# Graph attention stage: the sums of the weights as a column of the attention products, products of 256 and 258 columns, and VectorE work reordered

**Profile.** How to read it: one execution, slowest core, us unless ns; L and a number is a source line. 1 busy time by engine, 2 the same in 40 slices (tenths; PEclk the granted TensorE clock), 3 DMA queues, 4 the chain that set the end, 5 groups by cost and what they waited for, 6 DMA issues and landing times.

```text
span 956.0 us, 14967 instructions
## 1 busy us (share of the span) xinstructions
PE 944.3 (99%) x5293; PEld 843.6 (88%) x5293; DVE 704.3 (74%) x1322; ACT 498.9 (52%) x833; POOL 6.9 (1%) x24
## 2 busy tenths in 40 slices
PE   9999999999999999999999999999999999999998
PEld 8888888888888888888888888888888888888886
DVE  8998757777767767777677867777777777786774
ACT  7575545545555545555545555545555545555542
POOL 1000100000000000000000000000000000000000
PEclk9999999999999999999999999999999999999999
DMA  6200073222223232222222222232223222222301
GB/s 168 58 1 1 23 169 94 88 89 71 80 72 88 88 88 69 79 71 88 88 88 68 80 72 88 88 88 68 78 73 88 88 88 69 74 77 88 88 22 54
DMA packets 54781, 74.04 MB, mean 77 GB/s; under 512 B 3212, under 2 KB 36108, under 8 KB 54629
## 3 DMA queue, kind: packets, MB, share of 16 engines
q1 hardware_dynamic: 54704, 73.65, 26.0%
q10 hardware_dynamic: 50, 0.05, 0.0%
HBM read 72.41 MB, written 1.28 MB: 77 GB/s over the span
## 4 chain that ended last, share of the span: by engine, by line
PE 92%; DVE 4%; DMA 3%; ACT 1%; issue 0%; SPq 0%; DVEq 0%
PE y_ps L1048 15%; PE y_ps L1049 15%; PE y_ps L1050 15%; PE r_ps L1048 14%; PE r_ps L1050 14%; PE r_ps L1049 13%; PE y_ps L1062 2%; DMA w_raw<-in_w 1%; DMA acc<-in_x 1%; DVE oh_src L662 1%; PE y_ps L1145 1%; DVE oh_dst L666 1%; PE r_ps L1153 1%; PE y_ps L1148 1%; PE y_ps L1146 1%
## 5 line engine op out<-in xcount | busy, mean ns | idle before, releaser
L1048 PE MATMUL y_ps<-w_hi,h_hi 128*125 128x512 f32 x640 | 252.0, 394 | 0.0
L1049 PE MATMUL y_ps<-w_lo,h_hi 128*125 128x512 f32 x640 | 251.8, 393 | 0.0
L1050 PE MATMUL y_ps<-w_hi,h_lo 128*125 128x512 f32 x640 | 251.4, 393 | 0.0
L905 DVE TENSOR_TENSOR h_lo<-g,h_hi 128x314 fp32r<-128x314 f32 (+1 forms) x192 | 114.1, 595 | 143.6 <-ACT h_hi L514 143.6
L1050 PEld LDWEIGHTS y_ps<-w_hi,h_lo 128*125 128x125 f32 x640 | 118.5, 185 | 29.9
L1048 PEld LDWEIGHTS y_ps<-w_hi,h_hi 128*125 128x125 f32 x640 | 118.8, 186 | 9.5
L1049 PEld LDWEIGHTS y_ps<-w_lo,h_hi 128*125 128x125 f32 x640 | 118.5, 185 | 9.3
L1050 PE MATMUL r_ps<-s_hi,wt_lo 128*128 128x314 f32 x372 | 115.1, 309 | 0.0
L1048 PE MATMUL r_ps<-s_hi,wt_hi 128*128 128x314 f32 x372 | 114.5, 308 | 0.5 <-DVE u L983 0.5
L1049 PE MATMUL r_ps<-s_lo,wt_hi 128*128 128x314 f32 x372 | 114.0, 306 | 0.0
L610 ACT ACTIVATE g<-z,b_now 128x314 f32<-128x314 f32 x62 | 34.6, 559 | 146.0 <-DVE z L1005 146.0
(11 more groups left out here) (157 smaller groups left out, 1570.7 us busy)
## 6 DMA issues: line engine op xcount, KB each, us to landing
w_raw<-in_w SPq DMA_DIRECT2D x128, 512.0 KB, 3.6
b_all<-in_b SPq DMA_DIRECT2D x1, 1920.0 KB
acc<-in_x SPq DMA_DIRECT2D x1, 1200.0 KB
out_x<-acc SPq DMA_DIRECT2D x5, 240.0 KB
xt_raw<-in_w_gnn SPq DMA_DIRECT2D x1, 1024.0 KB, 11.9
xn<-in_a_vec SPq DMA_DIRECT2D x2, 240.0 KB
xn<-in_b_w SPq DMA_DIRECT2D x1, 240.0 KB
b_all<-in_b SPq DMA_DIRECT2D x1, 80.0 KB
```

What stands on the lines that cost most here:

```text
L905: dve.tensor_tensor(h_lo[q % 2][:, tile, cols], g[:, tile, cols], h_hi[q % 2][:, tile, cols].bitcast(F32), ALU.subtract).then_inc(h_ready, 1)
L1048: pe.matmul(out_ap, lhs[0], rhs[0], start=start, stop=False, skip_group_check=onto)
L1049: pe.matmul(out_ap, lhs[0], rhs[1], start=False, stop=False, skip_group_check=onto)
L1050: return pe.matmul(out_ap, lhs[1], rhs[0], start=False, stop=stop, skip_group_check=onto)
```

**Timings so far.**

| | us |
|---|---|
| median of 3 runs | 959.6 (958.29 to 960.0) |
| the profiled execution | 957.84, its span 956.0 |
| TensorE busy in the span | 944.3 (99%) |
| VectorE busy in the span | 704.3 (74%) |
| ScalarE busy in the span | 498.9 (52%) |
| stretch 60 to 70 us: TensorE, VectorE, ScalarE busy | 8.14, 10.00, 9.80 |
| stretch 70 to 82 us | 10.48, 9.98, 9.86 |
| stretch 82 to 97 us | 14.99, 12.24, 3.80 |
| stretch 99 to 108 us | 8.49, 7.77, 5.26 |
| stretch 126 to 142 us | 16.00, 6.36, 5.85 |

**Reference program.**

```python
def _L0_gnn_ref(nodes, edge_index, W, b_w, a, b_a):      # 625 nodes, 10000 edges
    h = nodes @ W + b_w                                   # 625 x 512
    s_dst = h @ a[:D_OUT]
    s_src = h @ a[D_OUT:]
    e = leaky_relu(s_dst[dst] + s_src[src] + b_a, negative_slope=0.2)
    w = exp(e)
    denom = segment_sum(w, dst, num_segments=N)
    alpha = w / denom[dst]
    return segment_sum(alpha[:, None] * h[src], dst, num_segments=N)

x = x + _L0_gnn_ref(layernorm(x), ...)
x = x + _L0_ffn_ref(layernorm(x)[None], ...)[0]           # router tree and 8 experts 512 -> 2048 -> 512, gelu
```

**Change tried.** The hidden rows get two more columns: 1.0 in the high part and 0.0 in the low part. Each attention product is now two, of 256 and of 258 columns, in PSUM regions of different banks; the first column after the 512 holds the sum of the weights, and the separate sum products are gone. The denominator of a block is read out of that region behind its last product, by a maximum with the smallest normal number and a reciprocal, and the addition to x is in two parts. The weights are computed with one exponential: VectorE takes max(s_dst + s_src + b, 0), ScalarE takes exp(0.8 * that + 0.2 * (s_src + b)); the factor exp(0.2 * s_dst) of a target is left out, since it cancels in the division. The five exponentials follow the last one-hot step. Five more one-hot rows go from VectorE to ScalarE (`ACT_ROWS`). Four of the six low parts of the first expert's weights, and two small router operations, are at other places in VectorE's list. Waits of the router and of the first output products on `y_added`, and the places of the transposes of blocks 1 and 2 in TensorE's list, change with the PSUM regions.

Left out here are the hunks that only declare buffers and semaphores.

```diff
@@ -42,6 +42,9 @@
 EPS = 1e-5
 SLOPE = 0.2
 FLT_MAX = 3.4028234663852886e38
+FLT_MIN = 1.1754943508222875e-38
+DA = 256
+DB = D - DA + 2
 
 EDGES = 10000
 EC = EDGES // TB
@@ -53,12 +56,12 @@
 STEP = 4
 OH_STEPS = 3
 GROUPS = (7, 7, 6)
-ACT_ROWS = (1, 1, 2, 2, 2, 1, 1, 0, 0) + (1,) * 6 + (2,) * 4 + (0,)
+ACT_ROWS = (1, 1, 2, 2, 2, 1, 1, 0, 0) + (1,) + (2,) * 9 + (0,)
 WARM_UP = 9
 WIDE = 120
 PARTS = (slice(0, WIDE), slice(WIDE, TB))
 B2_STEP = 3
-CONSTS = 8
+CONSTS = 7
 assert sum(GROUPS) * STEP == EC and max(GROUPS) * STEP * TB < FIELD
@@ -267,6 +266,10 @@
         FRONT_HI = [wb_hi[s][:, 2 * t:2 * t + 2, :, :] for s in range(2) for t in range(2)] + [w2_hi[0][:, t, :] for t in range(2)]
         FRONT_LO = [wb_lo[s][:, 2 * t:2 * t + 2, :, :] for s in range(2) for t in range(2)] + [w2_lo[0][:, t, :] for t in range(2)]
 
+        AGG = ((y_ps[0:TB, 0, 0:DA], r_ps[0:TB, 1, 0:DB]), (y_ps[0:TB, 1, 0:DA], r_ps[0:TB, 0, 0:DB]),
+               (y_ps[0:TB, 2, 0:DA], r_ps[0:TB, 2, 0:DB]), (y_ps[0:TB, 3, 0:DA], y_ps[0:TB, 4, 0:DB]),
+               (y_ps[0:TB, 0, 0:DA], y_ps[0:TB, 1, 0:DB]))
+
         block = ctx.enter_context(nc.Block())
 
         @block.sync
@@ -344,7 +346,6 @@
             pool.affine_select(out=ident[:], in_=ident[:], compare_op=ALU.not_equal, fill=1.0, base=0,
                                pattern=[[-1, P]], channel_multiplier=1).then_inc(consts_ready, 1)
             pool.memset(minus_half[:], -0.5).then_inc(consts_ready, 1)
-            pool.memset(ones_f[:], 1.0).then_inc(consts_ready, 1)
             pool.memset(xt_hi[:, :, N:NT].bitcast(F32), 0.0).then_inc(consts_ready, 1)
             pool.memset(xt_lo[:, :, N:NT].bitcast(F32), 0.0).then_inc(consts_ready, 1)
             pool.memset(xt_raw[:, :, N:NT], 0.0).then_inc(consts_ready, 1)
@@ -354,6 +355,8 @@
 
             pool.wait_ge(ve_ready, 1)
             pool.tensor_tensor(rstd[:], var_eps[:], minus_half[:], ALU.pow).then_inc(rstd_ready, 1)
+            pool.memset(hg_hi[:, :, D:].bitcast(F32), 1.0).then_inc(sum_column_ready, 1)
+            pool.memset(hg_lo[:, :, D:].bitcast(F32), 0.0).then_inc(sum_column_ready, 1)
 
             for b in range(NB):
                 pool.wait_ge(ve_ready, 2 + b)
@@ -427,15 +430,13 @@
 
             def h_hi_part(b):
                 act.wait_ge(hg_ready, b + 1)
-                act.activation(hg_hi[:, b, :], h[:, b % 2, :], ACT.Copy).then_inc(hg_hi_ready, 1)
+                act.activation(hg_hi[:, b, 0:D], h[:, b % 2, :], ACT.Copy).then_inc(hg_hi_ready, 1)
 
             def exponentials(jb):
 
-                act.activation(ex_lin[:, jb, :], s_bc[:], ACT.Exp, bias=s_src_b[:, jb:jb + 1]).then_inc(ex_ready, 1)
-                if jb >= 2:
-                    act.wait_ge(ex_max, jb - 1)
-                act.activation(ex_sl[:, jb % 2, :], s_bc[:], ACT.Exp, bias=s_src_s[:, jb:jb + 1],
-                               scale=SLOPE).then_inc(ex_ready, 1)
+                act.wait_ge(relu_ready, jb + 1)
+                act.activation(ex_lin[:, jb, :], ex_lin[:, jb, :], ACT.Exp, bias=s_src_s[:, jb:jb + 1],
+                               scale=1.0 - SLOPE).then_inc(ex_ready, 1)
 
 
             act.wait_ge(iota_ready, 1)
@@ -474,13 +475,10 @@
             for jb in range(NB):
                 take_counts(1, jb)
             far(16)
-            act.wait_ge(sbc_copied, 2)
+            far(17)
+            far(18)
             act.wait_ge(scores_ready, 1)
-            exponentials(0)
-            far(17)
-            exponentials(1)
-            far(18)
-            for jb in range(2, NB):
+            for jb in range(NB):
                 exponentials(jb)
             for jb in range(NB - 1):
                 take_counts(2, jb)
@@ -702,6 +700,12 @@
                                              accum_out=s[:, b:b + 1]).then_inc(score_ready, 1)
                     dve.wait_ge(score_ready, 2 * b + half + 1)
 
+            def front_lo(*pieces):
+                for m in pieces:
+                    dve.wait_ge(front_hi_ready, m + 1)
+                    dve.tensor_tensor(FRONT_LO[m], FRONT_RAW[m], FRONT_HI[m].bitcast(F32),
+                                      ALU.subtract).then_inc(front_ready, 1)
+
             def graph_weight_lo(k):
                 dve.wait_ge(wg_hi_ready, k + 1)
                 dve.tensor_tensor(wg_lo[:, k, :], wg_raw[:, k, :], wg_hi[:, k, :].bitcast(F32),
@@ -709,12 +713,13 @@
 
             def graph_hidden_lo(b):
                 dve.wait_ge(hg_hi_ready, b + 1)
-                dve.tensor_tensor(hg_lo[:, b, :], h[:, b % 2, :], hg_hi[:, b, :].bitcast(F32),
+                dve.tensor_tensor(hg_lo[:, b, 0:D], h[:, b % 2, :], hg_hi[:, b, 0:D].bitcast(F32),
                                   ALU.subtract).then_inc(hg_lo_ready, 1)
 
-            def exp_max(jb):
-                dve.wait_ge(ex_ready, 2 * jb + 2)
-                dve.tensor_tensor(ex_lin[:, jb, :], ex_lin[:, jb, :], ex_sl[:, jb % 2, :], ALU.max).then_inc(ex_max, 1)
+            def positive_part(jb):
+
+                dve.tensor_scalar(ex_lin[:, jb, :], s_bc[:], s_src_b[:, jb:jb + 1], 0.0, ALU.add,
+                                  ALU.max).then_inc(relu_ready, 1)
 
 
             dve.wait_ge(edges_in, 32)
@@ -761,10 +766,7 @@
             transposed_lo(3)
             transposed_lo(4)
             one_hot_step(9)
-            for m in range(FRONT_PIECES):
-                dve.wait_ge(front_hi_ready, m + 1)
-                dve.tensor_tensor(FRONT_LO[m], FRONT_RAW[m], FRONT_HI[m].bitcast(F32),
-                                  ALU.subtract).then_inc(front_ready, 1)
+            front_lo(0, 1)
             dve.wait_ge(vec_in, 112)
             for b in range(NB):
                 scores(b)
@@ -783,14 +785,15 @@
                 add_upper(1, jb)
             one_hot_step(16)
             one_hot_step(17)
-            exp_max(0)
             one_hot_step(18)
-            exp_max(1)
             one_hot_step(19)
-            exp_max(2)
+            dve.wait_ge(sbc_copied, 2)
+            for jb in range(NB):
+                positive_part(jb)
 
             def weights(jb):
 
+                dve.wait_ge(ex_ready, jb + 1)
                 dve.wait_ge(up_added, NB + jb + 1)
                 dve.wait_ge(dn_added, 2 * NB + jb + 1)
                 w = ex_lin[:, jb, :].rearrange("p (f n) -> p f n", f=2)
@@ -801,6 +804,10 @@
                 dve.tensor_tensor(attn_lo[:, jb, :], ex_lin[:, jb, :], attn_hi[:, jb, :].bitcast(F32),
                                   ALU.subtract).then_inc(attn_lo_ready, 1)
 
+            dve.wait_ge(ffn_vec_in, 48)
+            dve.tensor_scalar(rb_neg[:], rb_col[:], -1.0, None, ALU.mult).then_inc(rb_ready, 1)
+            dve.wait_ge(rt_hi_ready, 1)
+            dve.tensor_tensor(rwt_lo[:], rwt[:], rwt_hi[:].bitcast(F32), ALU.subtract).then_inc(rt_ready, 1)
             add_lower(2, 0)
             add_upper(2, 0)
             for jb in range(NB):
@@ -812,18 +819,13 @@
                     add_lower(2, jb + 1)
                     add_upper(2, jb + 1)
                 weights(jb)
-                if jb in (1, 2):
-                    exp_max(jb + 2)
             weights_lo(NB - 1)
-
-            dve.wait_ge(ffn_vec_in, 48)
-            dve.tensor_scalar(rb_neg[:], rb_col[:], -1.0, None, ALU.mult).then_inc(rb_ready, 1)
-            dve.wait_ge(rt_hi_ready, 1)
-            dve.tensor_tensor(rwt_lo[:], rwt[:], rwt_hi[:].bitcast(F32), ALU.subtract).then_inc(rt_ready, 1)
 
             def second_layernorm(b):
                 dve.wait_ge(agg_done, b + 1)
-                dve.scalar_tensor_tensor(acc[:, b, :], y_ps[0:TB, b, :], rden[:, b:b + 1], acc[:, b, :],
+                first, second = AGG[b]
+                dve.scalar_tensor_tensor(acc[:, b, 0:DA], first, rden[:, b:b + 1], acc[:, b, 0:DA], ALU.mult, ALU.add)
+                dve.scalar_tensor_tensor(acc[:, b, DA:D], second[:, 0:D - DA], rden[:, b:b + 1], acc[:, b, DA:D],
                                          ALU.mult, ALU.add).then_inc(y_added, 1)
                 dve.wait_ge(y_added, b + 1)
                 layernorm_stats(b)
@@ -834,26 +836,25 @@
             def denominators(first, last):
 
                 blocks = slice(first, last)
-                dve.wait_ge(den_read, last)
-                dve.scalar_tensor_tensor(den_safe[:, blocks], den[:, blocks], 0.0, den[:, blocks],
-                                         ALU.is_equal, ALU.add).then_inc(dve_seq, 1)
-                dve.wait_ge(dve_seq, landed())
+                for b in range(first, last):
+                    dve.wait_ge(agg_done, b + 1)
+                    dve.tensor_scalar(den_safe[:, b:b + 1], AGG[b][1][:, D - DA:D - DA + 1], FLT_MIN, None,
+                                      ALU.max).then_inc(dve_seq, 1)
+                    landed()
+                dve.wait_ge(dve_seq, seq[0])
                 dve.reciprocal(rden[:, blocks], den_safe[:, blocks]).then_inc(dve_seq, 1)
                 dve.wait_ge(dve_seq, landed())
 
-            for b in range(3):
```

(77 more changed lines are left out.)

**Predicted.** TensorE bounds almost everywhere, VectorE and ScalarE the attention pace. About 0.7 us won by 97 us, 0.4 or more given back, 0.2 to 0.5 kept; 0.8 taken: 959.6 - 0.8 = 958.8 us, range 956.4 to 960.8.

**Effect.** Change in run time: -0.14%.

The changed kernel took 958.27 us (median of 22 executions, 957.33 to 959.28), the kernel before 959.7 us beside it (22 executions, 958.03 to 961.11). The ratio is 0.9986, 95% interval 0.998 to 0.9992: 0.8 to 1.9 us faster. The medians are not the whole of it. Executions of both kernels fall in two groups. After: 12 up to 958.41 us with 957.7, 10 from 958.58 us with 958.9. So the lower group won 0.6 us and the upper one 1.1 us, and the median before lay in its upper group while the median after lies in its lower one. The groups go with TensorE's mean granted clock: after the change the five executions at 0.999 took 957.3 to 957.8 us, and all ten of the upper group had 0.998 or less; but so had seven of the lower group.

The account below looks back on a forecast made before the run.

Parts of the forecast that it names:

- the best chance on a change within 0.2%: Whole kernel: chance 0.62 of a time within 0.2%, against 0.28 faster and 0.10 slower.
- The pace of the source blocks: Attention source blocks: VectorE and ScalarE set the pace, 3.13 us per block, so TensorE waits where it used to sum.
- The count stage: Count stage: waits of 1.52 and about 1 us end; first weights stay about 81 us; last-count wait saves 0.4 us.
- What is won at 97 us: End of the source blocks: missing last-count wait and summing before the last block win about 0.7 us by 97 us.
- The price on VectorE: Layer norms: four denominator steps of about 0.4 us each, against one before, and split additions give back 0.4 us or more.
- how block 4 gets its lead: Chain of block 4 to the router: comes 0.2 to 0.5 us earlier, after the price on VectorE.
- The split products: Attention products on TensorE: splitting 75 products of 0.23 us in two adds 0.01 us each, 0.75 us in all.
- I take 0.8 us in all: Whole kernel: a total gain of 0.8 us, 959.6 - 0.8 = 958.8 us.

**Why the prediction was right, and what it left out.**

The forecast was 958.8 us, 0.8 us faster, with a range of 956.4 to 960.8 and the best chance on a change within 0.2%. Measured were 958.27 us and 0.9986 of the time before (0.998 to 0.9992), 1.3 us. The range held and so did the chance. Of the reasons, those about the path were right in the main; but the path gives only 0.3 to 0.4 us in the traces, and the larger part of the gain comes from TensorE's clock, which the prediction didn't mention. That 958.8 us came so near is partly luck.

**The pace of the source blocks, right.** It was said that VectorE and ScalarE set 3.1 us per source block and that TensorE would wait where it used to sum. The weights of the second, third and fourth block start 3.12 us apart before and after (the fifth 2.3 us behind the fourth in both), and with the clock of TensorE at half for 3.3 us this pace still held.

**The count stage, right.** TensorE's waits of 1.05 and 1.52 us there are gone, its last count product ends 2.5 us earlier, and the first weights start at 80.45 us against 80.52, as five exponentials stand ahead of the reading. The lead from the missing wait for the last count was put at 0.4 us; it is 0.44 us (83.64 against 84.08).

**What is won at 97 us, a little low.** TensorE starts block 3 at 96.08 us; before, the sums of blocks 3 and 4 started at 97.04 us. 0.96 us, forecast 0.7.

**The price on VectorE, right; how block 4 gets its lead, not foreseen.** Four denominator steps of 0.38 to 0.45 us lie between the layer norms (forecast 0.4 each), and with the additions in two parts they use up all of VectorE's lead: 0.50 us at block 0, nothing at block 1 and at block 3 (102.98 us against 102.91). The layer norm of block 4 starts at 107.11 us against 107.53, 0.42 us earlier (forecast 0.2 to 0.5), because TensorE, without the 2.08 us of sums for blocks 3 and 4, transposes block 2 at 104.47 us instead of 105.67, and VectorE's wait of 0.73 us for it is gone. The prediction said that those 2.08 us are TensorE's while VectorE sets the pace there; in fact some of them come back at this wait and pay for the steps. With the VectorE part alone, sums in place, the wait was still 0.73 us; with the column alone it was gone. So the number was right and its way there partly another. The kernel before without its sum products, which pays neither for these steps nor for split products, reached block 4 in 25.99 us from the first weights, against 26.66 with the change and 27.01 before. The column alone, with the VectorE part as before, needs 27.01 us: all of the 1.0 us that the sums are worth on the path is given back, and the 0.35 us by which the whole change is shorter are about what the VectorE part has alone, 0.39.

**The split products, right.** A pair of 256 and 258 columns takes 0.24 us, one of 512 took 0.23. The Trainium skill, TensorE: Matmul & The Clock Gate, section Back-to-back issue gap, gives N / 2.4 + 2.5 ns as the gap of a product taken by itself, by which they would be 0.22 us for the pair and 0.216 for the one (estimates from that page); the traces are some 0.02 us above that. For a stream of products with a weight load each, which this is, it gives about 131 ns for 512 columns; here it was 232 ns, and the measurement decides.

**"I take 0.8 us in all": mis-sized.** By the prediction's own terms 0.2 to 0.5 us reach the router, and none of them gives the rest of the 0.8. The path alone indeed gives less. Of the 0.42 us at block 4, 0.34 reached the transfer of the output biases (125.91 against 126.25 us), and behind it the fourth weight piece sets the start of everything that follows: from its landing to the end are 815.4 to 815.6 us in nine traces. The transfer took 14.60 us after and 14.30 before in the two executions profiled, which is why both spans are 956.0 us. With that piece loaded ahead of the biases in both kernels, they took 957.38 and 957.94 us; of these 0.56 us their traces give 0.33 at block 4 and 0.20 at VectorE's last addition to the result, and the ten executions of the changed one lie in two groups 1 us apart around the median, so the rest is not shown to be the path.

The main cause of what was measured beyond that: **about half of the executions of the kernel before take 1.6 us more at a lower mean clock; in the one of them that was traced, TensorE's granted clock falls to 1.2 GHz at about 101 us for 3.3 us, where TensorE is the limit, and this costs 1.56 us. In the changed kernel the fall traced comes at 84 to 87 us, where TensorE waits for VectorE anyway, and costs nothing.** The numbers: 78 executions of the kernel before had a mean clock of 0.999 or more in 40, with 958.2 us in the middle, and of 0.998 or less in 38, with 959.9 us and none below 959.1. In the changed kernel 17 of 22 had 0.998 or less, and seven of these took 958.4 us or less: falls are no rarer, but they can be free. A trace of the kernel before in an execution of 960.51 us shows ten sum products of two columns from 97.5 to 99.6 us, then the clock at 0.51 from 101.0 to 104.4 us, and 28.57 us instead of 27.01 from the first weights to block 4; an execution with idle products in the waits of the count stage, caught with a fall behind the same products, needed 28.56 us. The same ten products stand in the trace without a fall (957.84 us), so they are not enough to cause one. The kernel before without any of its sum products had no such execution in ten, and took 957.15 us, ratio 0.9978 (0.9969 to 0.9987), twice what its shorter path explains. The changed kernel with 0.55 us of idle products put back for four of the five source blocks took 959.13 us, ratio 1.0004 (0.9993 to 1.0016), with four of 12 executions above 961 us; about 0.4 of that 0.9 us is the load itself on the path. The two groups of executions show how the gain is made up: the lower one went from 958.3 to 957.7 us, of which the path gives 0.3 to 0.4, and the upper one from 960.0 to 958.9 us; and the two medians, 959.7 and 958.27 us, lie in different groups. The upper group after the change is 1.2 us above the lower one, against 1.6 us before. The Trainium skill, TensorE: Matmul & The Clock Gate, section What's actually happening, says that the clock has two levels, 1.2 and 2.4 GHz, and that activity holds it up; the traces agree: granted 1.00 or 0.50, and each fall follows a stretch in which TensorE waited, or, at 97.5 us, was busy but with products of two columns.

**The two parts alone.** The VectorE and ScalarE part without the column took 959.5 us, ratio 1.0002 (0.9993 to 1.0011), though its path was 0.39 us shorter (26.62 us); 8 of 12 executions had a clock of 0.997 or less. The column without that part took 958.22 us, ratio 0.9992 (0.9983 to 1.0), on a path of 27.01 us, no shorter than before, and none of its 12 executions was above 959.5 us. Neither part alone is clear of no change. That together they have both, the shorter path and cheaper falls, is argued from these runs and not shown by one of its own.

**What stays open.** The changed kernel still has a second group of executions 1.2 us above the first. A fall at 109 to 113 us, behind a wait of TensorE that the change lengthened from 0.5 to 1.5 us, costs 0.9 to 1.2 us in traces of two related kernels; in the changed kernel itself it was not caught in a trace, nor was any execution of its upper group, so that its remaining falls cost less because of their place is argued. Nor was an execution of the VectorE part alone with a low mean clock, so it isn't shown where its clock falls. Idle products in the waits did not end the falls: 3 of 12 executions still had them in either kernel, and in the changed one these took 960.5 to 961.2 us, more than any without the idle products. The free fall at 84 to 87 us may keep a costly one away; no run tests that.

**What to carry to other kernels.**

Look at the spread of executions with their mean clock, not only at the median and one profile: a profile of 957.84 us was no picture of a kernel whose median was 959.7 us. Tiny products are not free filling between large ones: without its 25 of two columns the kernel before was 2.1 us faster, and only 1.0 us of that was their place on the path. Where TensorE has slack because another engine sets the pace, a fall of its clock can be absorbed: the one at 84 to 87 us cost nothing, the one at 101 us 1.56 us. And a step saved on one engine should be followed past the next engine's list: on VectorE four steps of 0.4 us and the split additions took back all of its lead by block 3, and only a wait that went away with TensorE's sums gave it 0.4 us again.

**What the runs showed of the hardware that was not expected.**

A fall of the clock came in some executions of a program and not in others: at 101 us in one of two traces of the kernel before, and behind the same ten products, at 99.8 us, with idle products in its earlier waits. In all six traces that have one it lasted 3.3 to 3.5 us. In five it began when TensorE had already gone back to other products, up to 1.8 us after; in the changed kernel with the weight piece ahead of the biases it began at 82.2 us, inside the wait of 2.28 us. The level was 0.50 each time. Products of 512 columns then start 0.43 us apart instead of 0.23, of 256 columns 0.21 instead of 0.12, of 314 columns 0.26 instead of 0.15. The same transfer of 2 MB and a weight piece behind it took 14.16 to 14.96 us in nine traces, and what lies before the first weights 80.43 to 81.30 us; together these two move a single profile by more than the change did.
